# A transformer layer's opening: first chunks in halves, first weights asked for at once, turns further ahead, two evacuations on VectorE

**Profiler page.** One profiled execution on the slowest core, in us unless ns is written; L12 is line 12 of the kernel. 1 busy time (PEld: TensorE's weight loads), 2 busy tenths in 40 slices (PEclk: granted clock), 3 DMA queues, 4 the chain that ended last, 5 costly groups with the idle time before them and its releaser, 6 DMA issues.

```text
span 450.8 us, 7250 instructions; the slowest of 8 cores (448.1 to 450.8 us)
## 1 busy us (share of the span) xinstructions
PE 431.2 (96%) x2284; PEld 208.3 (46%) x2284; DVE 296.3 (66%) x483; ACT 167.3 (37%) x182; POOL 213.1 (47%) x242
## 2 busy tenths in 40 slices
PE   6489999999999999999999999999999999999996
PEld 2366444444444444434445445455454444444443
DVE  1836756364646789996876765867656656764776
ACT  1766644544542522223614325234152141222330
POOL 1871101256575524464665665467563453656210
PEclk9679999999999999999999999999999999999999
DMA  7999821456745732221213133211124112111014
GB/s 197 243 200 202 218 90 52 104 142 181 226 129 201 207 121 61 88 87 53 88 49 109 53 120 97 93 48 48 68 72 141 47 49 93 47 49 65 31 48 186
DMA packets 15957, 49.58 MB, mean 110 GB/s; under 512 B 2202, under 2 KB 2202, under 8 KB 15920
## 3 DMA queue, kind: packets, MB, share of 16 engines
q1 hardware_dynamic: 9072, 31.51, 20.4%
q0 software_dynamic: 6272, 15.52, 15.4%
q10 hardware_dynamic: 576, 2.10, 1.7%
HBM read 47.32 MB, written 8.39 MB: 124 GB/s over the span
## 4 chain that ended last, share of the span: by engine, by line
PE 87%; DMA 5%; DVE 3%; issue 2%; POOL 2%; ACT 1%; DVEq 0%; SPq 0%; POOLq 0%; ACTq 0%
PE PS L359 55%; PE PS L488 12%; PE PS L508 12%; PE PS L327 3%; DMA WV<-WvT 3%; DMA XT<-x_pre 2%; PE PS L351 2%; PE PS L343 2%; PE PS L469 1%; PE PS L452 1%; ACT lnc L785 1%; POOL SQ L937 0%; DVE bn L588 0%; DVE bn L589 0%; DVE yT L667 0%
## 5 line engine op out<-in xcount | busy, mean ns | idle before, releaser
L359 PE MATMUL PS<-lnT,WV 128*128 128x512 bf16 x496 | 115.0, 379 | 0.6 <-DVE KP L738 0.6
L359 PE MATMUL PS<-lnT,WK 128*128 128x512 bf16 x496 | 115.1, 379 | 0.5 <-DVE KP L729 0.5
L819 ACT ACTIVATE TH<-PS 128x512 f32<-128x512 f32 x32 | 19.1, 596 | 166.4 <-PE PS L359 166.4
L359 PEld LDWEIGHTS PS<-lnT,WK 128*128 128x128 bf16 x496 | 47.7, 98 | 60.2 <-issue 4.8
L359 PEld LDWEIGHTS PS<-lnT,WV 128*128 128x128 bf16 x496 | 47.9, 98 | 56.0 <-issue 1.1
L359 PE MATMUL PS<-lnT,WR 128*128 128x512 bf16 x256 | 60.5, 379 | 0.0
L488 PE MATMUL PS<-WO,yT 128*128 128x512 bf16 x256 | 57.8, 379 | 0.0
L508 PE MATMUL PS<-WF,ln2T 128*128 128x512 bf16 x256 | 57.7, 379 | 0.0
L914 POOL TENSOR_TENSOR rs<-ve,kconst 128x1 f32<-128x1 f32 x32 | 17.9, 558 | 73.0 <-DVE ve L593 72.9
L785 ACT ACTIVATE lnc<-XT,nb,rs 128x1024 bf16<-128x1024 f32 x27 | 33.4, 1237 | 44.0 <-POOL nb L917 44.0
L745 DVE TENSOR_TENSOR_SCAN STA<-dec,carry,KP 128x512 f32<-128x512 f32 x32 | 45.2, 1411 | 5.5 <-DVE KP L738 5.5
(11 more groups left out here) (101 smaller groups left out, 489.7 us busy)
## 6 DMA issues: line engine op xcount, KB each, us to landing
XT<-x_own SPq DMA_DIRECT2D x18, 512.0 KB, 5.1
XR<-x_own SPq DMA_DIRECT2D x14, 512.0 KB, 3.3
out<-X SPq DMA_DIRECT2D x14, 512.0 KB, 2.7
XT<-x_pre SPq DMA_DIRECT2D x10, 512.0 KB, 8.5
X<-WfT POOLq DMA_DIRECT2D x8, 512.0 KB, 3.6
WK<-WkT POOLq DMA_DIRECT2D x8, 256.0 KB, 14.4
WV<-WvT POOLq DMA_DIRECT2D x8, 256.0 KB, 16.2
WR<-WrT POOLq DMA_DIRECT2D x8, 256.0 KB, 4.7
```

Source lines behind the costliest of these rows:

```text
L359: ins = e.matmul(psum, W[:, m * 1024 + kc * 128: m * 1024 + (kc + 1) * 128], lnT[:, o:o + 512], start=(kc == 0), stop=(kc == 7))
L819: e.activation(out=TH[i % 2][:], in_=bank(0), func=AF.Tanh, scale=0.5).then_inc(a_th, 1)
```

**Starting point.**

- time, median of 3 runs: 451.79 us (451.75 to 452.16)
- profiled execution, its own time: 452.38 us
- span of the profiled core (core 0): 450.8 us
- spans of the other cores: 448.1 to 449.6 us
- TensorE busy: 431.2 us (96%)
- VectorE, ScalarE, GpSimd busy: 296.3, 167.3, 213.1 us
- DMA busy share from 10 to 50 us: 1.01 to 1.07 of 16 engines
- granted TensorE clock from 10 to 20, 20 to 30, 30 to 40 us: 0.68, 0.64, 1.00

**Computes.**

```python
h = layernorm(x)
r = sigmoid(h @ Wr.T); k = h @ Wk.T; v = h @ Wv.T
dec = sigmoid(decay); log_decay = log(clip(dec, 1e-7))
scale = exp(t * log_decay)
state = cumsum(k * v / clip(scale, 1e-10), axis=time) * scale
x = x + (rmsnorm(r * state) * ln_w) @ Wo.T
lilora = up_aux @ (lora_up @ (lora_down @ down_aux))
h2 = layernorm(x)
x = x + h2 @ W.T + b + h2 @ lilora.T
```

**Modification.** Chunks 0 and 1 are loaded as two halves of 64 rows each, one half from SyncE's queue and one from ScalarE's. The chunks 4 to 7 all go from SyncE, each when the chunk four before it has landed; chunk 8 and the next two wait for seven normalised chunks. GpSimd asks for K0 and V0 (the tile 0 of Wk and Wv) as its first work instead of after chunk 0 has landed, makes the iota right behind, and asks for K1, V1 and the others later among its scales. TensorE gets 28 warming matmuls instead of 24, and five more after each of turns 0 and 1; turns 3, 6 and 7 move ahead of products that they stood behind, and the first products are reordered, with tile 1 of Wk on block 1 in two halves. The evacuations of chunks 6 and 7 move from ScalarE to VectorE, with a semaphore of their own, and the PSUM banks of turns 6 and others change.

```diff
@@ -128,7 +128,7 @@
         v_bn, v_mv, v_ve = sem("v_bn"), sem("v_mv"), sem("v_ve")
         v_bn2, v_mv2, v_ve2 = sem("v_bn2"), sem("v_mv2"), sem("v_ve2")
         v_sq = sem("v_sq")
-        v_uk, v_uv = sem("v_uk"), sem("v_uv")
+        v_uk, v_uv, v_ev = sem("v_uk"), sem("v_uv"), sem("v_ev")
         v_car = sem("v_car")
         v_st, v_cc, v_y = sem("v_st"), sem("v_cc"), sem("v_y")
         v_x1, v_oa, v_out = sem("v_x1"), sem("v_oa"), sem("v_out")
@@ -176,21 +176,29 @@
         def x_sem(c):
             if c < 8:
-                return d_x[c], 16
-            return d_x[(c - 8) % 3], 16 * ((c - 8) // 3 + 2)
+                return d_x[c], 32 if c < 2 else 16
+            k = (c - 8) % 3
+            return d_x[k], 16 * ((c - 8) // 3 + (3 if k < 2 else 2))
         def lnc_of(c):
             return lnc[c % 4] if c < 24 else lnc[c % 2]
         def turn_bank(c):
-            k = (1, 5, 3, 7)[c % 4] if c < 8 else 6 + c % 2 if c < 23 else 1
+            k = (1, 5, 3, 7, 1, 5, 7, 7)[c] if c < 8 else 6 + c % 2 if c < 23 else 1
             return bank(k).bitcast(BF16)
         def turns_of(n):
             return {3: (8, 9), 4: (10,), 5: (11,), 6: (12,), 7: (13, 14), 8: (15,),
                     }.get(n, (7 + n,) if n > 8 else ())
+        def wait_turned(e, c):
+            if c in (6, 7):
+                e.wait_ge(v_ev, c - 5)
+            else:
+                e.wait_ge(a_ev, c + 1 if c < 6 else c - 1)
         def own_chunk(i):
@@ -247,7 +255,7 @@
             def x_next(c):
-                e.wait_ge(a_ap, c - 3 if c < 11 else c - 2)
+                e.wait_ge(a_ap, 7 if c < 11 else c - 2)
                 x_load(c)
             def residual(g):
@@ -269,14 +277,18 @@
                 e.dma_start(out=out_h[g * 128:(g + 1) * 128, :], in_=x1_of(g)[:]
                             ).then_inc(st_sem(g), 16)
+            e.dma_start(out=x_tile(0)[0:64], in_=x_pre[0:64, :]
+                        ).then_inc(x_sem(0)[0], 16)
+            e.dma_start(out=ident[:], in_=id_h).then_inc(d_id, 16)
+            e.dma_start(out=x_tile(1)[0:64], in_=x_pre[128:192, :]
+                        ).then_inc(x_sem(1)[0], 16)
+            x_load(2)
             e.dma_start(out=cst[:], in_=cst_h).then_inc(d_cst, 16)
-            x_load(0)
-            e.dma_start(out=ident[:], in_=id_h).then_inc(d_id, 16)
-            x_load(2)
-            e.wait_ge(d_x[0], 16)
-            x_load(4)
-            e.wait_ge(d_x[2], 16)
-            x_load(6)
+            for c in range(4, 8):
+                e.wait_ge(*x_sem(c - 4))
+                x_load(c)
             for c in range(8, 27):
                 x_next(c)
             residual(0)
@@ -307,22 +319,23 @@
         def tensor_program(e):
             def block_ready(q):
-                e.wait_ge(a_ev, 4 * q + 4)
+                wait_turned(e, 4 * q + 3)
             def turn(c):
                 e.wait_ge(a_ap, c + 1)
                 if c == 0:
                     e.wait_ge(d_id, 16)
                 if 4 <= c < 8:
-                    e.wait_ge(a_ev, c - 3)
+                    wait_turned(e, (0, 1, 3, 6)[c - 4])
                 elif 8 <= c < 23:
                     e.wait_ge(v_uv, 2)
-                    e.wait_ge(a_ev, c - 1)
+                    wait_turned(e, c - 2)
                 elif c == 23:
                     e.wait_ge(v_uk, 16)
                 else:
-                    e.wait_ge(a_ev, c)
+                    wait_turned(e, c - 1)
                 for k in range(8):
                     ins = e.transpose(turn_bank(c)[:, k * 128:(k + 1) * 128],
                                       lnc_of(c)[:, k * 128:(k + 1) * 128], ident[:])
@@ -336,7 +349,7 @@
                     e.wait_ge(v_oa, g)
                 else:
-                    e.wait_ge(a_ev, 32)
+                    wait_turned(e, 31)
                     e.wait_ge(a_ev2, g)
                 src = lnc[2 + g % 2]
                 for k in range(8):
@@ -370,36 +383,47 @@
+            def zeros(count):
+                for _ in range(count):
+                    e.matmul(bank(6), warm[:, 0:128], warm[:], start=True, stop=True)
+            def quarter(m, q, h):
+                e.wait_ge(d_wk[m], 16)
+                ins_k = proj_half(bank(2 * m + q), WK, m, q, h)
+                e.wait_ge(d_wv[m], 16)
+                ins_v = proj_half(bank(4 + 2 * m + q), WV, m, q, h)
+                return ins_k, ins_v
             e.wait_ge(v_kc, 3)
-            for _ in range(24):
-                e.matmul(bank(0), warm[:, 0:128], warm[:], start=True, stop=True)
+            zeros(28)
             turn(0)
+            zeros(5)
             turn(1)
+            zeros(5)
             turn(2)
+            turn(3)
             e.wait_ge(a_ev, 2)
-            e.wait_ge(d_wk[0], 16)
-            proj_half(bank(0), WK, 0, 0, 0)
-            e.wait_ge(d_wv[0], 16)
-            proj_half(bank(4), WV, 0, 0, 0)
-            turn(3)
+            quarter(0, 0, 0)
             turn(4)
             e.wait_ge(a_ev, 4)
-            proj_half(bank(0), WK, 0, 0, 1)
-            proj_half(bank(4), WV, 0, 0, 1)
+            quarter(0, 0, 1)
             turn(5)
+            turn(6)
+            e.wait_ge(a_ev, 6)
+            quarter(0, 1, 0)
             e.wait_ge(d_wk[1], 16)
             proj(bank(2), WK, 1, 0)
-            turn(6)
+            turn(7)
             e.wait_ge(d_wv[1], 16)
             proj(bank(6), WV, 1, 0)
-            turn(7)
-            e.wait_ge(a_ev, 6)
-            proj_half(bank(1), WK, 0, 1, 0)
-            proj_half(bank(5), WV, 0, 1, 0)
-            e.wait_ge(a_ev, 8)
-            proj_half(bank(1), WK, 0, 1, 1).then_inc(p_k, 1)
-            proj_half(bank(5), WV, 0, 1, 1).then_inc(p_v, 1)
-            proj(bank(3), WK, 1, 1).then_inc(p_k, 1)
+            proj_half(bank(3), WK, 1, 1, 0)
+            wait_turned(e, 7)
+            ins_k, ins_v = quarter(0, 1, 1)
+            ins_k.then_inc(p_k, 1)
+            ins_v.then_inc(p_v, 1)
+            proj_half(bank(3), WK, 1, 1, 1).then_inc(p_k, 1)
             proj(bank(7), WV, 1, 1).then_inc(p_v, 1)
             for n in range(2, NP):
                 blk, m = n // 8, n % 8
@@ -528,7 +552,7 @@
                 e.wait_ge(v_uk, 16 + i)
                 if i == 0:
-                    e.wait_ge(a_ev, 23)
+                    wait_turned(e, 22)
                 proj(bank(6), WK, m, 4 + b).then_inc(p_k, 1)
                 if i >= 1:
                     e.wait_ge(v_uv, 16 + i)
@@ -614,6 +638,11 @@
             e.tensor_scalar_mul(nld[:], lnd[:], -1.0).then_inc(v_pro, 1)
             e.tensor_scalar_mul(bpre[:, 0:8], lnd[:], 2047.0).then_inc(v_pro, 1)
             e.tensor_scalar_mul(bpre[:, 8:16], lnd[:], 1023.0).then_inc(v_pro, 1)
+            for c in (6, 7):
+                e.wait_ge(p_t, c + 1)
+                e.tensor_copy(lnT_chunk(c),
+                              turn_bank(c).rearrange("p (k t) -> p k t", k=8)
+                              ).then_inc(v_ev, 1)
             e.wait_ge(v_pro, 10)
             for b in range(4):
                 e.tensor_scalar(bown[:, 8 * b:8 * b + 8], lnd[:], tb[:, b:b + 1],
@@ -771,10 +800,6 @@
         def scalar_program(e):
-            def x_load(c):
-                e.dma_start(out=x_tile(c)[:], in_=x_pre[c * 128:(c + 1) * 128, :]
-                            ).then_inc(x_sem(c)[0], 16)
             def staging_free(c):
                 if c >= 4:
                     e.wait_ge(p_t, c - 3 if c < 26 else c - 1)
@@ -838,20 +863,21 @@
                              in_=turn2_bank(g).rearrange("p (k t) -> p k t", k=8),
                              func=AF.Copy).then_inc(a_ev2, 1)
-            x_load(1)
-            x_load(3)
+            for c in range(2):
+                e.dma_start(out=x_tile(c)[64:128],
+                            in_=x_pre[c * 128 + 64:c * 128 + 128, :]
+                            ).then_inc(x_sem(c)[0], 16)
+            e.dma_start(out=x_tile(3)[:], in_=x_pre[3 * 128:4 * 128, :]
+                        ).then_inc(x_sem(3)[0], 16)
             e.wait_ge(v_kc, 1)
             e.activation(out=kc_[:, 1:2], in_=kc_[:, 0:1], func=AF.Exp
                          )
-            e.wait_ge(d_x[1], 16)
-            x_load(5)
             normalise(0)
             for c in range(1, 8):
                 normalise(c)
-                if c == 1:
-                    x_load(7)
-                evacuate(c - 1)
+                if c < 7:
+                    evacuate(c - 1)
                 if c == 2:
                     e.wait_ge(d_cst, 16)
                     e.activation(out=e8[:], in_=cst[:, 0:8], func=AF.Exp, scale=-1.0
@@ -863,7 +889,6 @@
                     e.wait_ge(a_pro, 2)
                     e.activation(out=cE[:], in_=lnd[:], func=AF.Exp, scale=2047.0,
                                  bias=kc_[:, 0:1]).then_inc(a_pro, 1)
-            evacuate(7)
             e.wait_ge(g_init, 1)
             e.wait_ge(v_pro, 10)
             decay_prefix(0)
@@ -962,22 +987,25 @@
```

(21 more changed lines are left out.)

**After the run.** The kernel now needs 0.67% more time.

The kernel takes 454.76 us in the median, beside 451.69 for the kernel before: a ratio of 1.0067 (95% interval 1.0054 to 1.0081). It is slower, and the forecast of 448.5 us falls. Medians here are over all runs of a kernel, ratios and intervals over its fast runs alone; in the others, as one of 503.38 us among the six after, the cores of one die are granted a lower clock.

What follows compares the result with a forecast made beforehand. The prediction took the opening to be bound by the arrival of its first data: about 27 us plus 10.9 us puts feature tile 2 at 37.7 against 40.89, some 3.2 us gained, so 448.5 us, range 446.0 to 451.0.

Steps and rivals of the forecast that it cites:

- a gain of 3.2 us: Opening up to feature tile 2: reached at 37.7 us against 40.89; later work is TensorE's own and moves with it.
- chunk 0 at about 7 us: Opening loads: chunk 0 split over two queues lands 2 to 3 us sooner, although K0 and V0 share the DMA engines.
- V0's wait: Opening: asking for V0 at once removes ScalarE's 3.69 us idle before evacuating chunk 3, whose turn stands behind V0.
- 10.9 us from there to feature tile 2: TensorE, from the quarter of block 1: matmuls and one turn remaining before feature tile 2, reached at 37.7 us.
- forecast for about 27 us: Start of the quarter of block 1: chunk 6 at about 22.5 us, some 3.5 us of work, then the evacuation behind it.
- Chunk 6 was to be the brake: Later chunks, all through one queue: chunk 6 lands at about 22.5 us; before, it was waited for until 23.33.
- The way to the slower side: K0 and V0 push chunks 4 to 7 back 4 us; TensorE idles until after 31 us: 452.9 us; slower 0.08.
- where the prediction had 3.5: Chunk 6 after landing: its statistics, scale and normalisation take some 3.5 us.
- Moving two evacuations off ScalarE: ScalarE's series in the opening: two evacuations of 1.02 us moved to VectorE take about 2 us off it.

**Why the prediction was wrong.**

The kernel became 0.67% slower (454.76 us), where a gain of 3.2 us to 448.5 had been forecast. The main cause is two parts of the change that both cost time. K0 and V0, asked for at time 0 instead of behind chunk 0, hold back chunks 1 and 2. TensorE's new order then ties it harder to the chunks. With both put back and the rest of the change kept, the kernel took 451.40 us, a ratio of 0.9987 (0.9972 to 1.0002) to the kernel before. The request alone put back gave 453.66 us, the order alone 453.24. So the request costs 0.3 to 0.4% and the order 0.4 to 0.5%, each with the other there or not.

- **The step that failed: the early request had no price for chunks 1 and 2.** The prediction said that K0 and V0 would share the DMA engines with the first chunks, put chunk 0 at about 7 us all the same, and gave the sharing no term behind it. Chunk 0 did come: its statistics began at 5.6 to 7.2 us. But the series of chunks no longer hung on it. Chunk 1's statistics began at 12.2 to 15.0 us and chunk 2's at 14.8 to 16.8, so ScalarE normalised chunk 2 at 18.9 us on the mean of the cores instead of 16.7. With the request put back behind chunk 0, chunk 1's began at 9.4 to 10.2 us and chunk 2 was normalised at 15.7. Made at time 0 in the old kernel, the request alone moved chunk 2's normalisation to 20.9 us and the time to 454.65 us (ratio 1.0074, 1.0048 to 1.0100). The Trainium skill, "DMA: Bandwidth & Descriptors", section "Queues, rings and completion order", says that each DMA engine goes round the queues that have work for it, packet by packet. The traces agree in that the queues share the engines: on core 1 from 2 us until chunk 1 had landed (12.7 us), packets of GpSimd's queue took 35% of the engines' time, SyncE's 24% and ScalarE's 32%; with the request put back (until 10 us) the three took 0, 43 and 53%. Not all of chunk 1's delay is this sharing. In the old kernel it was first in ScalarE's queue and had landed by 4.5 to 7.1 us, and the early request left it there (4.5 to 7.9); in the change its halves stand behind those of chunk 0 in both queues.

- **V0's wait was to be removed; in the profiled execution it was one core's wait.** The page shows the slowest core, core 0, on which TensorE waited 1.41 us for V0, and ScalarE 3.69 us for the turn behind it. On core 1 before, V0's product followed K0's at 21.55 us with no wait, and it had feature tile 2 at 38.63 us against 40.89 on core 0. The change left core 0 where it was (40.86 us), and five of the other cores rose above it, to 41.47 to 44.35. A wait on the slowest core is worth no more than its distance to the next core: 450.8 against 449.6 us of span.

- **The order was counted only in part.** The prediction had TensorE held in order at the quarter of block 1 (the products of tile 0 that wait for chunk 5), and its 10.9 us from there to feature tile 2 are right: 10.86 us on core 1 (33.49 to 44.35). The error was when it begins, forecast for about 27 us and measured at 29.3 to 33.5. (The sum had a slip as well: 27 and 10.9 make 37.9, not 37.7.) In the kernel before, only 6.95 us of work stood behind the same wait (31.68 to 38.63 on core 1), because tile 1 on block 0 was done while chunk 5 was on its way. The first quarter, too, had gone ahead of turn 3 and now stands behind it: 24.2 us on the mean, 19.9 before. Moving that quarter back alone gained nothing (454.57 us); tile 1 back alone gave 453.91, at the edge of the noise; the whole order back gave 453.24. This fits two bounds within a microsecond of each other, of which the later sets the time.

- **Chunk 6 was to be the brake; it was not.** The prediction put its landing at 22.5 us. On core 1 after, VectorE took chunk 6 at 24.83 us without waiting for it: it was busy with the chunks that had come late before it. The way to the slower side that the prediction named, chunks 4 to 7 pushed back and TensorE idle behind turn 6, gave 452.9 us; it came out worse and by chunks 1 and 2. Chunk 6 becomes the brake only when K0 and V0 are asked for later: then turn 6 was waited for 3.07 us on core 1. Even then the forecast's start at 27 us is not reached: chunk 6 was taken at 23.7 us on the mean, its statistics, scale and normalisation took 4.4 us on core 1 (25.18 to 29.56) where the prediction had 3.5, and the quarter of block 1 began at 29.3 us on the mean. So the early request explains some 1.8 us of the 4.1 by which the quarter came late (31.1 us on the mean), and these two terms, too small by 1.2 and 0.9 us, most of the rest.

- **The clock had no term, and only a small part of the loss is its.** On core 1 after, the first quarter took 3.41 us at a granted clock of 0.50; at full clock it took core 0 1.75 us. In the kernel before it took 3.41 us on core 1 as well. Five cores of the change had full clock there, three did not, the slowest among them; that is 1.7 us not gained on the core that sets the time. On core 1 the clock came back at about 30 us, at about 23 before, so that turn 4 and the product behind it took 0.9 us longer than at full clock. Whether the fourteen added warming matmuls had a part in this no run tells.

- **Moving two evacuations off ScalarE** brought copies of 0.69 us on VectorE in place of 1.00 to 1.02. The runs did not separate this, the halves, the single queue, the matmuls or the later weight requests. Together these parts are worth at most 0.28% where the request comes late and the order is the old one (the interval of the run with both put back), and perhaps nothing. Where the request comes early they are worth more: some 0.5%, from 454.65 us in the old kernel with the early request to 453.24 in the new one with the old order.

What stays open: most of the 0.5 us that the change gains after feature tile 2 (on core 3 some 0.25 us of it is a wait of TensorE for ScalarE 165 us later, 1.11 us before and 0.86 after); why the cores differ more in their opening after (40.1 to 44.4 us) than before (38.4 to 40.9), beyond chunks that land at different times and the clock; and what sets on which cores the clock comes back early.

**What to carry to other kernels.**

While the DMA engines are busy (here at a mean busy share of 0.6 to 1.1 from 2 to 14 us), a request moved forward is paid for by something else that was on its way: ask which transfer lands later, and whether the series of work hangs on that one, not only on the first. Before a wait on the slowest core is priced, look at the other cores: what they do not share is worth only the distance to them, and another execution may show another core. An in-order engine should have work that needs nothing new queued ahead of each wait; two bounds that lie close together hide each other, so test them singly and together.

**What was not expected of the hardware.**

VectorE copied 128x1024 bfloat16 values from PSUM in 0.69 us, where ScalarE needed 1.00 to 1.02 us for a tile of the same size. Core 1 after:

```profile
33.21 0.69 DVE L643 COPY lnT<-PS 128x1024 bf16<-128x1024 bf16 x1 [2.06 <-PE PS L340]
```

Turns 1 to 3 began a microsecond after their normalisation had ended, as the next evacuation on ScalarE ended: on core 1 after, chunk 3 was normalised by 23.04 us and turned at 24.23, with an evacuation ending at 24.08 between. Turn 6 began 0.25 us after its normalisation (32.25, 32.50), although an evacuation was running. In the kernel before, turns 1 and 2 on core 1 began late in the same way, and no run here tells why.
